# Router's logits in two column halves, and a reordered attention with narrower waits around the experts

### What is the reference?

```python
scores = softmax(xf @ gate_w.T)                    # router: 1024 x 512 by 512 x 64
topk_w, topk_idx = top_k(scores, 6)
gx = xp[buf_tok]                                   # gather each expert's rows
g, u = split(einsum('ech,ehi->eci', gx, gate_up_proj))
eo = einsum('eci,eih->ech', silu(g) * u, down_proj) * buf_w
routed = zeros.at[buf_tok].add(eo)                 # scatter-add
shared = (silu(xf @ sg.T) * (xf @ su.T)) @ sd.T    # shared expert
out = x + routed + shared
```

### Which lines change?

The logits of 512 tokens are formed as two products of 256 columns into partitions 0 to 63 and 64 to 127 of a bank, copied at 128 x 256, and turned by two transposes instead of four. ScalarE's exponential gets a place of its own in the list (X), and S is now TensorE's and VectorE's part. In a period, x2T, Tb2, v2_1, the exponentials of a1 and b2, and the shared expert's g00, g01 change places. VectorE copies K3y behind Ta1. At the entry of the experts TensorE waits for banks 0 and 1 alone, and for the others behind the third expert's gate and up products; at the end the one-hot products wait for the last but one expert's output first.

```diff
--- before.py
+++ after.py
@@ -75,7 +75,7 @@
 
 
 def score(t, name):
-    return [("S", name, t)]
+    return [("S", name, t), ("X", name, t)]
 
 
 def rest(t, name):
@@ -105,36 +105,40 @@
         o += rest(t + 1, "a0")
     o += both(t, "K0", "K1")
     if nxt:
-        o += score(t + 1, "a1")
+        o += [("S", "a1", t + 1)]
     if t:
         o += job(t - 1, "x3T")
     if nxt:
-        o += job(t + 1, "Ta0") + rest(t + 1, "a1")
-    o += job(t, "v2_0") + score(t, "b0") + both(t, "K2", "K3")
+        o += job(t + 1, "Ta0")
+    o += job(t, "v2_0")
+    if nxt:
+        o += [("X", "a1", t + 1)] + rest(t + 1, "a1")
+    o += score(t, "b0") + both(t, "K2", "K3")
     if nxt:
         o += job(t + 1, "Ta1")
     o += rest(t, "b0")
+    if nxt:
+        o += both(t + 1, "Aa0", "Aa1")
+    o += job(t, "v2_1")
     if pre:
         o += [("stat", "ln1", t + 2)]
-    if nxt:
-        o += both(t + 1, "Aa0", "Aa1")
-    o += job(t, "v2_1") + score(t, "b1")
+    o += score(t, "b1")
     if pre:
         o += [("norm", "ln1", t + 2)]
     if nxt:
         o += job(t + 1, "o") + norm(t + 1, "ln2")
     o += both(t, "K4") + job(t, "Tb0") + rest(t, "b1")
+    o += job(t, "v2_2") + [("S", "b2", t)] + both(t, "Ab0") + [("X", "b2", t)]
     if nxt:
         o += job(t + 1, "x2T")
-    o += job(t, "v2_2") + score(t, "b2") + both(t, "Ab0")
     if pre:
         o += job(t + 2, "xT") + rest(t, "b2") + job(t + 2, "k") + job(t, "Tb1") + job(t + 1, "a") + both(t, "Ab1")
-        o += job(t + 2, "q") + job(t, "Tb2") + job(t + 1, "aT") + both(t, "Ab2")
+        o += job(t, "Tb2") + job(t + 2, "q") + job(t + 1, "aT") + both(t, "Ab2")
     elif nxt:
-        o += job(t, "g00") + rest(t, "b2") + job(t, "Tb1") + job(t + 1, "a") + both(t, "Ab1") + job(t, "g01", "Tb2") + job(t + 1, "aT")
+        o += rest(t, "b2") + job(t, "Tb1") + job(t + 1, "a") + both(t, "Ab1") + job(t, "Tb2", "g00", "g01") + job(t + 1, "aT")
         o += both(t, "Ab2") + job(t, "g02")
     else:
-        o += job(t, "gl0") + rest(t, "b2") + job(t, "Tb1", "u00") + both(t, "Ab1") + job(t, "gt0", "Tb2") + [("exps", 0, t)]
+        o += job(t, "gl0") + rest(t, "b2") + job(t, "Tb1", "u00") + both(t, "Ab1") + job(t, "Tb2", "gt0") + [("exps", 0, t)]
         o += job(t, "u01") + both(t, "Ab2") + job(t, "u02") + [("top", 0, t)]
     o += job(t, "o2") + [("stat", "ln3", t)]
     if pre:
@@ -539,7 +543,7 @@
                 if kind == "stat":
                     act.wait_ge(ln_var[name][0], t + 1)
                     nc.scalar.activation(std[name], mv[name][:, 1:2], ACT.Sqrt, bias=eps5).then_inc(ln_std[name][0], 1)
-                elif kind == "S":
+                elif kind == "X":
                     n, w = NTH["S"][name, t], 2 * SQ * len(pairs_of(name))
                     wait_unit(act, masked_ready, name, t)
                     if n >= 3:
@@ -586,7 +590,7 @@
                         nc.scalar.activation(rms[:, 0:1], ss[:, 0:1], ACT.Sqrt, bias=eps6, scale=1.0 / QR)
                         nc.scalar.activation(rms[:, 1:2], ss[:, 1:2], ACT.Sqrt, bias=eps6, scale=1.0 / KL).then_inc(rms_std[0], 1)
                     elif name[0:2] == "gl":
-                        to(lgT[0:E], bank_of(name, t)[0:E, :])
+                        to(lgT[:, 0:256], bank_of(name, t)[:, 0:256])
                     elif name[0] == "g" and name[1] != "t":
                         wait_filled(act, name, t)
                         hid = (hid_first, hid_second)[int(name[1])]
@@ -734,11 +738,12 @@
 
                         h = int(name[2])
                         of = slice(h * NT // 2, (h + 1) * NT // 2)
-                        logits = bank[:, 0:NT // 2 * E].rearrange("p (t e) -> p t e", e=E)
+                        logits = bank[:, 0:NT // 2 * E].rearrange("p (k c e) -> p c k e", c=2, e=E)
+                        top = mx8[:, of].rearrange("p (c k) -> p c k", c=2)
                         wait_filled(dve, name, t)
-                        chained(nc.vector.tensor_reduce(mx8[:, of], logits, AX.X, ALU.max))
-                        copies(nc.vector.tensor_tensor(lg[:, of], logits, mx8[:, of].unsqueeze(2).to_broadcast([P, NT // 2, E]),
-                                                       ALU.subtract), name, t)
+                        chained(nc.vector.tensor_reduce(top, logits, AX.X, ALU.max))
+                        copies(nc.vector.tensor_tensor(lg[:, of].rearrange("p (c k) e -> p c k e", c=2), logits,
+                                                       top.unsqueeze(3).to_broadcast([P, 2, 2, E]), ALU.subtract), name, t)
                     elif name[0] == "d":
                         m = int(name[1])
                         wait_filled(dve, name, t)
@@ -811,7 +816,10 @@
                     nc.vector.scalar_tensor_tensor(row_of, idx_w[:, 0], -1.0, spare, ALU.add, ALU.add).then_inc(rows_known[0], 1)
 
             for kind, name, t in STEPS:
-                step(kind, name, t)
+                if (kind, name) != ("job", "K3y") or t == NT - 1:
+                    step(kind, name, t)
+                if (kind, name) == ("job", "Ta1") and t:
+                    step("job", "K3y", t - 1)
 
             def expert(i, r):
                 dve.wait_ge(silu_done[0], at(silu_done, i, r + 1))
@@ -963,12 +971,14 @@
                     ready()
                     wait_copied(pe, *(("x3T", k) for k in range(h * NT // 2, (h + 1) * NT // 2)))
                     for k in range(KD):
-                        last = mm(bank[0:E, :], WgT[:, k], x3nT[:, k, h * 512:(h + 1) * 512], start=k == 0, stop=k == KD - 1)
+                        for c in range(2):
+                            of = h * 512 + c * 256
+                            last = mm(bank[c * E:(c + 1) * E, 0:256], WgT[:, k], x3nT[:, k, of:of + 256], start=k == 0, stop=k == KD - 1)
                 elif name[0:2] == "gt":
                     h = int(name[2])
                     ready(f"gl{h}")
-                    for k in range(NT // 2):
-                        last = nc.tensor.transpose(bank[:, k * E:(k + 1) * E], lgT[0:E, k * P:(k + 1) * P], cst[0:E, C_ID:C_ID + E])
+                    for k in range(2):
+                        last = nc.tensor.transpose(bank[:, k * P:(k + 1) * P], lgT[:, k * P:(k + 1) * P], ident)
                 elif name[0:2] == "rk":
 
                     ready()
@@ -1154,11 +1164,17 @@
                     if type(i) is not int or i * R + r + 1 < E:
                         turn(i, r + 1)
                     gate_and_up(i, r)
+                    if type(i) is int and i * R + r == 2:
+                        banks_free(*range(2, JB))
                     if r % 2 == 0 and (type(i) is not int or i * R + r > 0):
                         down_products(i, r // 2 - 1)
 
-            for k in range(JB):
-                pe.wait_ge(copied[k][0], JOBS_IN[k])
+            def banks_free(*banks):
+
+                for k in banks:
+                    pe.wait_ge(copied[k][0], JOBS_IN[k])
+
+            banks_free(0, 1)
             pe.wait_ge(rows_known[0], 1)
             turn(0, 0)
             experts(0)
@@ -1168,9 +1184,11 @@
             down_products(E // R - 1, Q - 1)
 
             pe.wait_ge(last_known[0], 2)
-            pe.wait_ge(eo_ready[0], E)
+            pe.wait_ge(eo_ready[0], E - 1)
             for t in range(NT):
                 mm(last_bank[t][:, :], last_tokens[:, 0, t], eo[:, (E - 2) % G], start=True, stop=False)
+                if t == 0:
+                    pe.wait_ge(eo_ready[0], E)
                 mm(last_bank[t][:, :], last_tokens[:, 1, t], eo[:, (E - 1) % G], start=False, stop=True).then_inc(last_filled[0], 1)
 
 
```

### What does the profiler show before the change?

One profiled execution on the slowest core, in us unless ns is written; L12 is line 12 of the kernel. 1 busy time (PEld: TensorE's weight loads), 2 busy tenths in 40 slices (PEclk: granted clock), 3 DMA queues, 4 the chain that ended last, 5 costly groups with the idle time before them and its releaser, 6 DMA issues.

```text
span 815.4 us, 15889 instructions
## 1 busy us (share of the span) xinstructions
PE 784.1 (96%) x6192; PEld 548.5 (67%) x6192; DVE 405.5 (50%) x923; ACT 261.4 (32%) x511; POOL 254.9 (31%) x220
## 2 busy tenths in 40 slices
PE   5999999999999999999999999999999999999996
PEld 4676666776666677564744657877877777877762
DVE  2467584875747577572556752343323232322225
ACT  2337253462725446244320202222222222222210
POOL 2312112121111212010003413555555565555530
PEclk9999999999999999999999999999999999999999
DMA  9760000000000000210002608999999999999958
GB/s 341 296 227 8 14 2 2 14 2 15 2 1 14 1 15 2 88 50 1 14 1 66 232 9 318 357 336 324 328 325 338 327 328 332 316 324 336 306 135 313
DMA packets 47015, 131.66 MB, mean 161 GB/s; under 512 B 8764, under 2 KB 10428, under 8 KB 46960
## 3 DMA queue, kind: packets, MB, share of 16 engines
q1 hardware_dynamic: 32912, 106.16, 34.9%
q0 software_dynamic: 14048, 24.72, 13.3%
HBM read 114.53 MB, written 24.64 MB: 171 GB/s over the span
## 4 chain that ended last, share of the span: by engine, by line
PE 68%; DMA 21%; DVE 4%; issue 3%; ACT 1%; POOL 1%; SPq 0%; POOLq 0%; DVEq 0%; ACTq 0%
DMA sums<-arena 16%; PE job_bank L952 9%; PE s_all L1132 8%; PE job_bank L1052 7%; PE job_bank L987 5%; PE job_bank L1058 4%; PE job_bank L921 4%; PE job_bank L926 4%; DMA arena<-experts_w 3%; PE job_bank L931 3%; PE job_bank L944 3%; PE job_bank L995 3%; PE job_bank L1145 3%; PE s_all L1083 2%; PE s_all L1074 2%
## 5 line engine op out<-in xcount | busy, mean ns | idle before, releaser
L1132 PE MATMUL s_all<-arena 128*128 128x128 f32 x1536 | 182.6, 275 | 3.8 <-DMA arena<-experts_w 2.0
L1132 PEld LDWEIGHTS s_all<-arena 128*128 128x128 f32 x1536 | 176.5, 192 | 5.9 <-issue 3.9
L468 POOL TENSOR_TENSOR arena<-arena,rden 128x512 f32<-128x512 f32 (+1 forms) x40 | 38.3, 957 | 327.2 <-DVE rden L694 327.2
L506 POOL DMA_INDIRECT sums<-arena x62 | 98.3, 1586 | 117.1 <-DVE arena L839 63.2
L497 POOL DMA_INDIRECT arena<-x3n_rows,arena x64 | 67.2, 1050 | 41.6 <-issue 35.7
L618 ACT ACTIVATE arena<-s_all 64x384 f32<-64x384 f32 x64 | 31.0, 484 | 142.3 <-PE s_all L1132 142.3
L608 ACT COPY arena<-job_bank 128x512 f32<-128x512 f32 x64 | 37.4, 586 | 122.3 <-PE job_bank L1118 122.1
L537 ACT COPY arena<-job_bank 128x512 f32<-128x512 f32 (+3 forms) x106 | 55.4, 530 | 62.1 <-PE job_bank L921 21.0
L839 DVE TENSOR_SCALAR arena<-job_bank,arena 128x512 f32<-128x512 f32 x64 | 45.1, 746 | 54.7 <-PE job_bank L1148 36.5
L952 PE MATMUL job_bank<-arena 128*128 128x512 f32 x160 | 70.6, 596 | 0.0
L1052 PEld LDWEIGHTS job_bank<-arena 128*128 128x128 f32 x480 | 56.0, 192 | 10.5 <-issue 10.1
(11 more groups left out here) (133 smaller groups left out, 1115.9 us busy)
## 6 DMA issues: line engine op xcount, KB each, us to landing
arena<-experts_w SPq DMA_DIRECT2D x64, 640.0 KB, 10.9
arena<-experts_w SPq DMA_DIRECT2D x64, 512.0 KB, 8.0
arena<-mw SPq DMA_DIRECT2D x5, 960.0 KB, 14.7
arena<-woT SPq DMA_DIRECT2D x1, 2560.0 KB, 11.2
sums<-arena SPq DMA_DIRECT2D x8, 256.0 KB, 10.5
x3n_rows<-arena SPq DMA_DIRECT2D x8, 256.0 KB, 2.0
sums<-x_all SPq DMA_DIRECT2D x2, 1024.0 KB, 9.6
x_all<-sums SPq DMA_DIRECT2D x8, 256.0 KB, 5.7
```

The source lines that it names most:

```text
L468: nc.gpsimd.tensor_tensor(p, p, rden[:, n % 3, 0:heads].unsqueeze(2).to_broadcast([P, heads, SQ]), ALU.mult).then_inc(norm_done[0], 1)
L506: nc.gpsimd.indirect_dma_start(sums[e % 2], bass.IndirectOffsetOnAxis(row_of[:, e:e + 1], 0), eo[:, e % G], None, bounds_check=TOK - 1, oo ...
L1132: last = mm(gu_bank[r % 2][:, m * P:(m + 1) * P], w[:, k, m], gxT[:, r % 2, k * P:(k + 1) * P], start=k == 0, stop=k == KD - 1)
```

### How long did it take before?

| | |
|---|---|
| time, median of 3 | 818.09 us (816.18 to 820.16) |
| profiled execution, its own time | 817.29 us |
| its span | 815.4 us |
| PE busy | 784.1 us (96%) |
| DVE busy | 405.5 us (50%) |
| ACT busy | 261.4 us (32%) |
| POOL busy | 254.9 us (31%) |
| chain that ended last, share PE | 68% |
| chain that ended last, share DMA | 21% |
| granted TensorE clock, mean | 0.999 |

### What was expected?

TensorE was taken to bound the kernel up to the experts, whose stage, paced by weight traffic and scatter-adds, should shift whole. Router 3.8 us and attention 2.2 us off 818.1 us gave 812.1 us, range 808.5 to 816.5.

### What happened to the run time?

New time over old: 1.0039, so close to no change.

The changed kernel takes 821.67 us (median of 11 runs, 819.48 to 824.95), the kernel before on the same chip 818.35 us (11 runs, 816.18 to 820.35): 1.0039 times as long, 95% interval 1.0027 to 1.0051. It is 0.4% slower, 3.3 us by the medians, and outside the predicted range.

What follows compares the result with a forecast made beforehand.

Steps and rivals of the forecast that it cites:

- The router: Logits products in two column halves, about 1.9 us instead of 3.58 us, and fewer transposes, both twice: 3.8 us saved.
- The attention's waits: TensorE's waits there, 4.4 us for VectorE's copies, 1.3 us for Ab0's, 0.5 us for normalised queries: 2.2 us gained.
- x2T and the exponential behind Ab0: Attention: with Tb2 moved ahead of q, should remove most of the remaining waits; part of the 2.2 us.
- Copying Ta1 ahead of K3y: VectorE's copies in the attention: brings little, as Ta1 is filled only when K3y's copy nearly ends.
- Tb2 ahead of q: Attention: with x2T and the exponential moved behind Ab0, should remove most of the remaining waits; part of the 2.2 us.
- The experts' entry and the end: Entry: first turn still waits 0.70 us for the last addition; end: last product is off the chain. Both bring nothing.
- The strongest way to end slower: Late exponentials and x2T cost 0.8 us in each of eight tiles, scatter-adds absorb the router's gain: about 821 us; slower 0.07.

### Why was the prediction wrong?

Forecast was 812.1 us, faster; measured were 821.67 us against 818.35 us. The main cause of the slowdown is the attention's new order on the engines that empty PSUM: ScalarE's exponential of the last score unit (b2) and its copy of x2T (the turned input of the second attention) were put behind the values job Ab0, and VectorE's copy of K3y (a product that the scores of b1 read) behind that of Ta1 (the turned probabilities of a1). Job a, named below, is the low-rank projection that reads x2T, and Aa1 the values job that reads Ta1. With these two put back and all else of the change kept, the kernel took 812.61 us, 0.9927 of the kernel before; with the first alone put back 814.95 us, with the second alone 818.77 us. In the traces the first costs 0.55 us in each middle tile and 1.84 us in the tile before the last, the second 0.44 us a tile. That 812.61 us lies near the forecast is in part a coincidence: the router's share is as forecast, but the rest was gained with the main move of the forecast undone.

- **The router, 3.8 us: right.** It was taken from products of the same form in the profile (four of 256 columns in alternating halves of the array in 1.01 us). A logits product takes 1.88 us instead of 3.58 us, and the router's part alone, put on the kernel before, made it 813.87 us, 0.9942, with 3.9 us less from the tile before the last to the experts. The Trainium skill, "TensorE: Matmul & The Clock Gate", Part 3 on packing small matmuls, says that matmuls in different tiles of the array run at the same time; the trace agrees, with 3.58 / 1.88 = 1.90 for two column halves in float32.
- **The attention's waits, a gain of 2.2 us: wrong in sign.** This is the step that failed. The prediction said that x2T and the exponential behind Ab0, and Tb2 (the turned probabilities of b2) ahead of q (the query product of a later tile), would remove most of TensorE's waits for copies. In its place the attention took 6.4 us more: the move of x2T and the exponential cost 5.1 us and that of K3y's copy 3.1 us, and the other reorderings gave back 1.8 us. Even with the two losing moves put back, the waits for VectorE's copies fell only from 4.4 to 3.9 us and the one ahead of a stayed at 1.3 us. The prediction looked at the waits that the moves were to end and not at what ScalarE does meanwhile. ScalarE loads a table ahead of the exponential, 1.28 us in the trace, and another 1.28 us ahead of the square roots of job a. In the kernel before, x2T's copy and the exponential's load fall ahead of the copies of Ab0 (L553), which TensorE ends only at 219.79 us, so ScalarE was waiting there anyhow, from 217.96 us:

```profile
217.96 0.97 ACT L537 COPY arena<-job_bank 128x512 f32<-128x512 f32 x2 [0.87 <-PE job_bank L915]
218.95 1.28 ACT L547 ACT_TABLE_LOAD   x1
220.76 0.42 ACT L547 ACTIVATE arena<-arena 128x256 f32<-128x256 f32 x1 [0.53 <-DVE arena L689]
221.09 0.73 ACT L553 COPY arena<-job_bank 64x256 f32<-64x256 f32 x2
```

  In the kernel after, ScalarE idles 0.71 and 1.10 us there and then has everything to do at once:

```profile
221.56 0.37 ACT L541 COPY arena<-job_bank 128x256 f32<-128x256 f32 x1 [0.71 <-PE job_bank L952]
223.03 0.75 ACT L557 COPY arena<-job_bank 64x256 f32<-64x256 f32 x2 [1.10 <-PE job_bank L1049]
223.79 1.28 ACT L551 ACT_TABLE_LOAD   x1
225.09 0.42 ACT L551 ACTIVATE arena<-arena 128x256 f32<-128x256 f32 x1
225.53 1.56 ACT L541 COPY arena<-job_bank 128x512 f32<-128x512 f32 x3
```

  x2T is the first of those three copies, done at 226.12 us; a starts at 226.17 us after 0.84 us of waiting. Putting the exponential behind x2T's copy took that wait away and returned nothing in the middle tiles (48.79 us either way): the table load then delayed a's sums, and the wait came out one job later. With x2T's place put back and the exponential left behind Ab0, a middle tile took 48.77 us; with the exponential's place put back and x2T left late, 48.55 us; with both put back, 48.24 us. In the tile before the last it is x2T that costs, 1.59 us of the 1.84 us; in the changed kernel a waits 1.61 us there. The change also moved the shared expert's product away from ahead of a in that tile, so less work is left to cover x2T's copy; that this is why it costs more there was not isolated by a run. The Trainium skill, "ScalarE: Activation LUTs", section "What ACT_TABLE_LOAD costs", gives about 1.28 us for the load itself, and the trace agrees with 1.28 us; it adds a drain of about 1.38 us to each switch, and no such gap stands around this load (it starts 0.01 us behind the copy ahead of it, and the exponential at 225.09 us, 0.02 us after its end), so 1.28 us is the price that counts here.
- **Copying Ta1 ahead of K3y "brings little": wrong, it costs.** Of five rotating banks, Aa1's second one is the one that K3y held five jobs earlier. Aa1 therefore waits for both copies, whichever comes first. Before, K3y was copied while Ta1 was still being turned; in the changed kernel VectorE idled until Ta1 was there and then did both, one after the other, 1.16 us from 210.31 us. Aa1's wait went from 0.49 to 0.91 us. Undone alone, it gave back 0.44 us a tile. The rows before, three copies in one row, the last of them Ta1's:

```profile
205.75 1.91 DVE L646 COPY arena<-job_bank 128x384 f32<-128x384 f32 x3 [1.49 <-PE job_bank L1058]
207.81 0.46 PE L1039 MATMUL job_bank<-arena 64*32 64x64 f32 x32 [0.49 <-DVE arena L646]
```

  and after, Ta1's copy and K3y's in one row:

```profile
210.31 1.16 DVE L650 COPY arena<-job_bank 128x512 f32<-128x512 f32 x2 [0.66 <-PE job_bank L966]
211.57 0.46 PE L1049 MATMUL job_bank<-arena 64*32 64x64 f32 x32 [0.91 <-DVE arena L650]
```
- **Tb2 ahead of q: the direction was right.** With the two losing moves put back, a middle tile takes 0.36 us less than before. In the chain of the kernel before, a copy of 0.43 us by VectorE stood ahead of Ab2 (the values job that reads Tb2) in four of the five middle tiles, and it is gone from the chain of the kernel after. By the two timelines 0.16 of the 0.36 us are gained from job aT, just ahead of Ab2, to the end of the tile, and 0.20 us ahead of aT. What this move gains alone was not isolated by a run.
- **The experts' entry and the end bring nothing: right at the end, wrong in the reason for the entry.** The prediction held that the experts' first product, the turn of the gathered rows, would still wait for the last addition. It put the last additions d6 and d7 into banks 0 and 1 by a miscount; with 340 jobs over five banks d7 lies in bank 4 and d6 in bank 3. The first turn does start at once, where 1.07 us lay before. But from the row table, which opens the experts' stage, to the end it takes 330.0 us (before) and 331.8 us (router's part alone) with the old entry and the old end, and 330.4 to 333.8 us in the seven kernels with the new ones: no gain is seen at the end. That the stage is set by its weight loads and scatter-adds, and not by when TensorE enters it, fits this but is not shown; a gain of 1 us would hardly show above the spread of these numbers.
- **The strongest way to end slower** was named as 0.8 us more of waiting in each of eight tiles behind the later exponentials and x2T, at 821 us. That wait came true almost to the number (0.84 us ahead of a), but ending slower was given a chance of 0.07; the other half of that sentence, that the experts' stage would absorb the router's gain, did not come true. That 821 us lies so near the measured 821.67 us is luck: eight waits of 0.8 us on 818.1 us make 824.5 us if the router's gain is absorbed, and 820.7 us only if it is kept, and the loss by K3y's copy was not in that sentence.

The sum of what was found, for the two profiled executions: start +1.4, K3y 7 x 0.44 = +3.1, x2T and the exponential 6 x 0.55 + 1.84 = +5.1, the other reorderings -1.8 (5 x -0.36 in the middle tiles; +0.3 in the tile before the last and about -0.3 left over in the first stretch cancel), router -3.9, experts' stage +0.6, together +4.5 us: 819.9 - 815.4. Without the start it is 3.1 us, near the 3.3 us between the medians.

### What carries over to other kernels?

In this kernel the busiest engine's waits did not end when its products changed places; what counted was when the copying engine got to the copy. Before an operation of ScalarE is moved, read that engine's own timeline in the stretch, with its table loads: a load that ran while the engine was idle becomes part of the chain when it lands behind a late product. And with rotating banks, a copy may be needed twice, for its data and for its bank: before putting it behind another, see which job writes that bank next.

### What was not expected of the hardware?

The start of the kernel differs from execution to execution by more than a microsecond. TensorE's query product of tile 0, 32 matmuls, took 3.81 to 3.82 us in five of the nine profiled executions and 5.38 to 5.68 us in the other four (the changed kernel and three of its variants, though none of them differs there in its order). In the kernel after, from its chain:

```profile
6.19 2.04 PE job_bank L910 x8
...
11.95 5.48 PE job_bank L929 x32
```

The first product (L910) took 2.04 us for eight matmuls, and the same line takes 1.06 us in a later tile. The longest matmul of the query product's line took 553 ns against a median of 275 ns, twice as long (377 ns in the kernel before), while the granted clock stands at 1.00, the 2.4 GHz level, in every two microseconds of 6 to 18 us. So the start ran at half pace for longer in these executions, without showing in the granted clock. No run tells what sets the four apart; one of them is the kernel with both losing moves put back, which was the fastest of all by its median, so this does not decide the comparison. It makes 1.4 us of the difference between the two single profiles above.
